# The first stage of a graph layer's preparation: x in two transfers, normalizing on ScalarE, one order of work for two chains of products

## The edit

- The loads of `src` and x, and the stores of brow and acc, are each two transfers, of 112 and of 13 partitions.
- `mask` gets memory of its own, in bfloat16.
- Mean and variance of x are taken behind the running sums, before the sums over partitions are used. A new tile `shift` holds -mean/std. ScalarE normalizes (Identity with scale and bias), three groups ahead of the transposes. `norms(0)` to `norms(4)` stand between the steps that make the places.
- Only groups 5 to 9 have two batches each beside them; a node has seven batches, 4 and 3. `on_act` is every second batch.
- The products nd of a node and their copy come after the first part of the next node's batches (`last`, `summed`), VectorE's xgT and tab (`finish`) after the first two batches of the next node; pre comes behind them. `sums_out` stores acc a node later.

```diff
+    EARLY = G // 2
+    NODE = ((4, 3),) * G
-        mask = xT[0:EP, :, :, :].rearrange("p g c n -> p (g c n)")[:, 0:G * EC].rearrange("p (g c) -> p g c", g=G)
+        mask = sb("mask", [EP, G, EC], BF16)
         def on_act(b):
-            return b % 5 in (1, 3, 4)
+            return b % 2 == 1
 # SyncE
-            sp.dma_start(keep["x"][:, :, :], a["x"].rearrange("(g p) d -> p g d", p=NG)).then_inc(x_in, 16)
+            x_by_group = a["x"].rearrange("(g p) d -> p g d", p=NG)
+            for p in (slice(0, 112), slice(112, NG)):
+                sp.dma_start(keep["x"][p, :, :], x_by_group[p, :, :]).then_inc(x_in, 16)
...
                 sp.wait_ge(row_pre, t + 1)
-                sp.dma_start(rows[:, 0:3 * MUL], brow[t % 2][:, :]).then_inc(row_out[t % 2], 16)
-                sp.wait_ge(acc_ready, t + 1)
-                sp.dma_start(rows[:, 3 * MUL:ROW], keep["acc"][:, t, :]).then_inc(row_out[t % 2], 16)
+                for p in parts:
+                    sp.dma_start(rows[p, 0:3 * MUL], brow[t % 2][p, :]).then_inc(row_out[t % 2], 16)
+                if t > 0:
+                    sums_out(t - 1)
+            sums_out(G - 1)
 # VectorE
             dve.tensor_copy(small[:, 0, :], rank[:, :, EC - 1]).then_inc(totals, 1)
+            dve.wait_ge(x_in, 32)
+            for t in range(G):
+                ins = dve.bn_stats(stats[:, t, :], keep["x"][:, t, :])
+            link(ins)
+            for t in range(G):
+                ins = dve.bn_aggr(mv[:, t, :], stats[:, t, :])
+            ins.then_inc(var_done, 1)
             dve.wait_ge(prefixed, 1)
...
+            dve.wait_ge(std_done, 1)
+            link(dve.reciprocal(rstd[:, :], std[:, :]))
+            dve.scalar_tensor_tensor(shift[:, :], mv[:, :, 0], -1.0, rstd[:, :], ALU.mult, ALU.mult).then_inc(norm_ready, 1)
...
             link(ins)
+            norms(0)
             link(dve.tensor_tensor(rank[:, 0:5, :], rank[:, 0:5, :], rank[:, 5:10, :], ALU.add))
+            norms(1)
...
-            dve.wait_ge(std_done, 1)
-            link(dve.reciprocal(rstd[:, :], std[:, :]))
-            for t in range(G):
-                dve.tensor_scalar(keep["acc"][:, t, :], keep["x"][:, t, :], mv[:, t, 0:1], rstd[:, t:t + 1],
-                                  ALU.subtract, ALU.mult).then_inc(xn_ready, 1)
-            for t in range(G):
-                batches(front_batches(t))
+            norms(EARLY - 1)
+            for t in range(EARLY, G):
+                batches(front_batches(t - EARLY))
                 norms(t)
...
-                batches(node_batches(t, 2))
             for t in range(G):
-                node(t)
+                first = node_batches(t, 0)
+                batches(first[0:2])
+                if t > 0:
+                    finish(t - 1)
+                batches(first[2:])
+                batches(node_batches(t, 1))
+            finish(G - 1)
 # ScalarE
-            act.wait_ge(parts_ready, 1)
+            act.wait_ge(norm_ready, 1)
+            def normed(t):
+                act.activation(keep["acc"][:, t, :], keep["x"][:, t, :], ACT.Identity, scale=rstd[:, t:t + 1],
+                               bias=shift[:, t:t + 1]).then_inc(xn_ready, 1)
+            for t in range(3):
+                normed(t)
             for t in range(G):
                 turned(t)
-                batches(front_batches(t))
+                if t + 3 < G:
+                    normed(t + 3)
+                if t == EARLY:
+                    act.wait_ge(parts_ready, 1)
+                if t >= EARLY:
+                    batches(front_batches(t - EARLY))
...
                 batches(node_batches(t, 0))
+                if t > 0:
+                    summed(t - 1)
                 act.wait_ge(pre_ps, t + 1)
 # TensorE, in node(t): p0 and g1, then
+                batches(node_batches(t, 0))
+                if t > 0:
+                    last(t - 1)
                 wait(pe, tab_done, t - 1)
                 for m in range(3):
                     pe.matmul(ps_pre[t % 2][:, m, :], xT[:, t, 1 + m, :], wpre1[:, :], start=True, stop=True)
...
                 ins.then_inc(pre_ps, 1)
-                batches(node_batches(t, 0))
...
                 batches(node_batches(t, 1))
-                batches(node_batches(t, 2))
+            def last(t):
                 pe.wait_ge(g_ready, 2 * t + 2)
```

More of the change, by code:

```diff
@@ L112, in prepare @@
         rstd = sb("rstd", [NG, G])
+        shift = sb("shift", [NG, G])
         eps_t = sb("eps_t", [NG, 1])
@@ L160, in prepare @@
         xn_ready = sem("xn_ready")
+        norm_ready = sem("norm_ready")
         split_hi = sem("split_hi")
@@ L189, in prepare @@
         row_pre = sem("row_pre")
+        sum_out = sem("sum_out")
         row_out = [sem(f"row_out{k}") for k in range(2)]
@@ L196, in node_batches @@
         def node_batches(t, part):
-            first = G * FRONT + sum(sum(n) for n in NODE[:t]) + sum(NODE[t][:part])
+            first = (G - EARLY) * FRONT + sum(sum(n) for n in NODE[:t]) + sum(NODE[t][:part])
             return range(first, first + NODE[t][part])
         def on_act(b):
-            return b % 5 in (1, 3, 4)
+            return b % 2 == 1
         def act_batches(n):
@@ L207, in _, with sums_out @@
         def _(sp):
-            sp.dma_start(a_int[:, :], a["src"].rearrange("(p c) -> p c", p=EP)).then_inc(a_in, 16)
-            sp.dma_start(keep["x"][:, :, :], a["x"].rearrange("(g p) d -> p g d", p=NG)).then_inc(x_in, 16)
+            edges_by_row = a["src"].rearrange("(p c) -> p c", p=EP)
+            for p in (slice(0, 112), slice(112, EP)):
+                sp.dma_start(a_int[p, :], edges_by_row[p, :]).then_inc(a_in, 16)
+            x_by_group = a["x"].rearrange("(g p) d -> p g d", p=NG)
+            for p in (slice(0, 112), slice(112, NG)):
+                sp.dma_start(keep["x"][p, :, :], x_by_group[p, :, :]).then_inc(x_in, 16)
+            def sums_out(t):
+                sp.wait_ge(acc_ready, t + 1)
+                for p in (slice(0, 112), slice(112, NG)):
+                    sp.dma_start(scratch["rows"][t * NG:(t + 1) * NG, :][p, 3 * MUL:ROW], keep["acc"][p, t, :]
+                                 ).then_inc(sum_out, 16)
             for t in range(G):
                 rows = scratch["rows"][t * NG:(t + 1) * NG, :]
+                parts = (slice(0, 112), slice(112, NG))
                 sp.wait_ge(row_pre, t + 1)
-                sp.dma_start(rows[:, 0:3 * MUL], brow[t % 2][:, :]).then_inc(row_out[t % 2], 16)
-                sp.wait_ge(acc_ready, t + 1)
-                sp.dma_start(rows[:, 3 * MUL:ROW], keep["acc"][:, t, :]).then_inc(row_out[t % 2], 16)
+                for p in parts:
[3 more added lines that the diff above has]
+            sums_out(G - 1)
             for k in range(2):
                 sp.wait_ge(row_out[k], 32 * (G // 2))
+            sp.wait_ge(sum_out, 32 * G)
         @block.gpsimd
@@ L255, in link, with norms @@
                 dve.wait_ge(dve_step, done[0])
-            dve.wait_ge(a_in, 16)
+            def norms(t):
+                dve.wait_ge(sq_ready, t + 1)
+                wait(dve, n1_sum, t)
+                dve.tensor_tensor(n1a[:, :], sq[t % 2][:, 0, :], sq[t % 2][:, 1, :], ALU.add).then_inc(sq_sum, 1)
+                dve.wait_ge(sq_sum, t + 1)
+                dve.tensor_tensor(n1s[:, t, :], n1a[:, :], sq[t % 2][:, 2, :], ALU.add).then_inc(n1_sum, 1)
+            dve.wait_ge(a_in, 32)
             link(dve.tensor_copy(a_f[:, :], a_int[:, :]))
@@ L285, in _ @@
             link(ins)
+            norms(0)
             link(dve.tensor_tensor(rank[:, 0:5, :], rank[:, 0:5, :], rank[:, 5:10, :], ALU.add))
+            norms(1)
             link(dve.tensor_tensor(rank[:, 0:2, :], rank[:, 0:2, :], rank[:, 2:4, :], ALU.add))
+            norms(2)
             link(dve.tensor_tensor(rank[:, 0, :], rank[:, 0, :], rank[:, 1, :], ALU.add))
             link(dve.tensor_tensor(pos_i[:, :], rank[:, 0, :], rank[:, 4, :], ALU.add))
+            norms(3)
             dve.tensor_scalar(part_i[:, 0, :], pos_i[:, :], 7, None, ALU.logical_shift_right)
@@ L355, in _, with finish @@
             link(dve.tensor_tensor(keep["w2"][:, 1, :], w2_raw[:, :], keep["w2"][:, 0, :].bitcast(F32), ALU.subtract))
-            def node(t):
-                batches(node_batches(t, 0))
[L359 to L362, removed]
+            def finish(t):
                 dve.wait_ge(g_ready, 2 * t + 2)
@@ L453, in node, with summed @@
                                bias=mv[:, t, 0:1]).then_inc(x_added, 1)
-                batches(node_batches(t, 2))
+            def summed(t):
                 act.wait_ge(nd_ps, t + 1)
@@ L460, in _ @@
                 node(t)
+            summed(G - 1)
         @block.tensor
@@ L534, in _ @@
                 node(t)
+            last(G - 1)
 def edges(nc, a, keep, scratch):
```

10 lines of the change are left out of this document (3 added, 7 removed).

## The program it belongs to

```python
x = _layernorm(x)                              # 1250 x 512
pre = irrep_linear(x, W_pre0, b_pre0, W_pre1)  # p0, p1
n1 = sqrt(sum(x1 * x1, -1) / 3)                # x0, x1 = split(x)
g = silu(concat([x0, n1]) @ W_g1 + b_g1) @ W_g2 + b_g2
x = irrep_linear(merge(g[:, :128], x1 * g[:, 128:, None]), W_nd0, b_nd0, W_nd1)
self_x = x
```

## Where the time went without the edit

| | before |
|---|---|
| median of three runs | 2033.65 us |
| the profiled execution's own time | 2030.58 us |
| its span | 2028.9 us |
| TensorE busy | 1887.0 us (93%) |
| VectorE busy | 1622.4 us (80%) |
| ScalarE busy | 1496.9 us (74%) |
| GpSimd busy | 1085.4 us (53%) |
| mean granted TensorE clock | 0.974 |

### Its profile

How to read it: one execution, slowest core, us unless ns; L and a number is a source line. 1 busy time by engine, 2 the same in 40 slices (tenths; PEclk the granted TensorE clock), 3 DMA queues, 4 the chain that set the end, 5 groups by cost and what they waited for, 6 DMA issues and landing times. The chain is left out here.

```text
span 2028.9 us, 40922 instructions
## 1 busy us (share of the span) xinstructions
PE 1887.0 (93%) x11147; PEld 1410.8 (70%) x11147; DVE 1622.4 (80%) x3904; ACT 1496.9 (74%) x4160; POOL 1085.4 (53%) x1094
## 2 busy tenths in 40 slices
PE   1777599999999999999999999998869999999997
PEld 1466366666666666666666666665669888988896
DVE  8966399999999999999999999999446444644462
ACT  2987599999999999999999999997435444544452
POOL 0000788888888888888888888884001111111110
PEclk9988799999999999999999999999979999999999
DMA  2011444555444444454444555551266777777773
GB/s 77 14 32 40 145 152 152 155 156 157 154 153 153 151 154 157 154 157 153 154 151 151 158 155 156 154 153 56 89 222 209 247 234 241 233 235 237 253 225 94
DMA packets 116412, 318.17 MB, mean 157 GB/s; under 512 B 17462, under 2 KB 66931, under 8 KB 116189
## 3 DMA queue, kind: packets, MB, share of 16 engines
q0 software_dynamic: 43232, 172.97, 28.3%
q1 hardware_dynamic: 70155, 141.42, 21.0%
q10 hardware_dynamic: 2802, 1.17, 0.3%
HBM read 277.04 MB, written 17.20 MB: 145 GB/s over the span
## 5 line engine op out<-in xcount | busy, mean ns | idle before, releaser
L625 POOL DMA_INDIRECT rec<-in_rec,ids x332 | 345.9, 1042 | 101.2 <-DVE feat L745 94.5
L636 POOL DMA_INDIRECT rows<-node_rows,rec x332 | 323.5, 974 | 78.0 <-issue 77.6
L645 POOL TENSOR_TENSOR v<-rows,w 128x384 f32<-128x384 f32 x332 | 328.5, 1017 | 31.8 <-DVE w L681 28.9
L916 PE MATMUL ps_sum<-feat,oh 128*125 128x512 f32 x664 | 340.4, 594 | 2.9 <-DVE w L737 2.9
L805 ACT ACTIVATE term<-rows,rec 128x128 f32<-128x128 f32 x996 | 323.6, 392 | 0.0
L745 DVE SCALAR_TENSOR_TENSOR feat<-feat,rec,v 128x128 f32<-128x128 f32 x996 | 287.2, 339 | 0.1
L1576 PE MATMUL ps_h<-xT,w 128*128 128x256 f32 x1920 | 250.0, 286 | 1.3 <-DVE w L1513 1.3
L1477 ACT ACTIVATE gate<-ps_h,raw 128x256 f32<-128x256 f32 (+1 forms) x136 | 58.5, 431 | 260.6 <-PE ps_h L1576 149.9
L1576 PEld LDWEIGHTS ps_h<-xT,w 128*128 128x128 f32 x1920 | 239.1, 190 | 14.7 <-issue 10.2
L904 PE MATMUL ps_f<-w,z 64*128 64x512 f32 x664 | 242.2, 444 | 2.0 <-issue 1.9
L907 PE MATMUL ps_s<-w,z 64*128 64x512 f32 x664 | 242.3, 444 | 0.0
(11 more groups left out here) (282 smaller groups left out, 4368.6 us busy)
## 6 DMA issues: line engine op xcount, KB each, us to landing
raw<-in_wc SPq DMA_DIRECT2D x136, 769.0 KB, 5.5
q0s<-tab SPq DMA_DIRECT2D x166, 125.0 KB
rec<-in_rec,ids POOLq DMA_INDIRECT x332, 3.5
rows<-node_rows,rec POOLq DMA_INDIRECT x332, 4.4
x<-in_x SPq DMA_DIRECT2D x1, 2500.0 KB
node_rows<-acc SPq DMA_DIRECT2D x10, 250.0 KB
out_x<-x SPq DMA_DIRECT2D x10, 224.0 KB
x_rows<-acc SPq DMA_DIRECT2D x10, 224.0 KB
```

Source lines behind the costliest of these rows:

```text
L625: pool.indirect_dma_start(out=rec[s % R][:, t, 0:REC], out_offset=None, in_=a["rec"], in_offset=bass.IndirectOffsetOnAxis(ap=keep["ids"][: ...
L636: pool.indirect_dma_start(out=rows[k][:, t, :], out_offset=None, in_=scratch["rows"], in_offset=bass.IndirectOffsetOnAxis(ap=rec[s % R][:, ...
L645: pool.tensor_tensor(v3[:, t, :, :], rows[k][:, t, 4 * MUL:ROW].rearrange("p (m u) -> p m u", m=3), w[:, t, MUL:2 * MUL].unsqueeze(1).to_b ...
L916: pe.matmul(ps_sum[:, :], oh[c][:, t, :], feat[:, t, 0:4 * MUL], start=(t == 0), stop=False)
```

## Measured

Faster: a run takes 1.3% less time than it did.

The changed kernel takes 2006.81 us (median of four runs) against 2032.91 (median of four runs of the kernel before, taken with them). The ratio is 0.9872, 95% interval 0.9855 to 0.9889: 1.1 to 1.5% faster, clear of noise. One of the changed kernel's four executions, at 2037.35 us with a granted clock of 0.960 against 0.975 to 0.978 in the others, was slow, and the ratios here leave such executions out. The forecast was 2008.

What follows compares the result with a forecast made beforehand. Prepare was taken as bound by VectorE's chain first, both engines nearly full next, then ScalarE in the nodes. Last store -24.2 and store -1.0 sum to -25.2: 2030.6 becomes 2005.4, 2008 against the median; range 1998 to 2019.

Steps and rivals of the forecast that it cites:

- Batches start at 37.3: First stage, VectorE's chain: terms summing to -4.4 us bring the first batch from 41.66 to 37.3.
- rival 3: First stage: x isn't earlier, not spreading or held by the weights; -12 us, 2021.5; 4 us with x at 20; chance 0.08.
- it lands at about 13 (with weights on the same engines, up to 16): First stage: x's load, issued at about 2 us, is there when wanted at 16.3, removing VectorE's wait of 1.05 us.
- First hT 21.1 us later: Second stage: five turns in place of ten, ScalarE finishing at 54.9; first hT at 58.4 instead of 77.87, -19.5 us.
- Node stage 121.1: Node stage: ScalarE bounds, 102.6 us busy plus 18.5 of waits, against 125.8 before; last store issued at 179.5.
- its 6 and 8: Node stage, ScalarE's waits: 5 x 1.2 = 6 us in even nodes, and 8 us for TensorE's fallen clock in four of five.
- The question is whether those ten are free there.: Node stage: ten batches postponed from the second stage, 15 us of its gain, fit into VectorE's 37.1 us of waiting.
- The store -1.0: End of prepare: the split last store moves its 256 KB in 0.9 us instead of 2.1, with about 0.25 for another issue.
- Sum -25.2: Whole of prepare: last store issued 24.2 us earlier and 1.0 us less behind it; 2030.6 becomes 2005.4 for the profiled execution.
- Rival 2: Node stage: ScalarE's waits stay at 21 us, TensorE late in both kinds of node; -20 to -23, 2012; chance 0.22.
- rival 1: Node stage: TensorE's clock stays up, waits 10.5 us instead of 18.5; -33.2, 2000; chance 0.14.
- Rival 4: Node stage: TensorE's clock stays at 0.5, counting from a mean clock under 0.63; +41.7 - 1.0, 2074; chance 0.04.

Runs made afterwards that it cites:

- weights_sp: The changed kernel with the 24 weight transfers issued from SyncE's queue behind x instead of from ScalarE's queue beside it; 2009.9 us, ratio 0.9868.
- sp_four_late: The changed kernel with weights behind x on SyncE's queue, four batches beside groups 5 to 9, six a node, and VectorE's step groups and w2 split late; 1993.3 us.
- front_four: The changed kernel with four batches beside each of groups 5 to 9 instead of two, and six instead of seven in a node; 1999.2 us, ratio 0.9844.
- stores_one: The changed kernel with the stores of brow and acc in one transfer of 125 rows each again; 2015.2 us, one run.

## Review

### Why the prediction was right

The forecast was 2008 for the median and 2005.4 for the profiled execution; they are 2006.8 and 2006.25. By its steps:

- **Batches start at 37.3: 41.05.** All of the 3.75 us is x. This is the case that rival 3 priced at 4 us ("With x at 20"), with a chance of 0.08 for the whole rival. The step that failed is "it lands at about 13 (with weights on the same engines, up to 16)". The rate of 283 GB/s was right while it lasted (258 to 299); that the engines would stay full at 85 to 147 GB/s behind it, was not worked out. The forecast's bound of 16 holds only with the weights out of the way (16.3 in weights_sp); beside them x landed at 18.3 to 20.0. The other terms hold: `src` 0.36 earlier at L285, 21.0 us from the statistics on, norms waiting 0.27 us in all, and the bfloat16 mask 2.44 and 4.71 us for ten, as in float32 (2.44 for L267, 4.71 for L283).
- **First hT 21.1 us later: 21.5.** (Two small slips stand in the working: five turns of 3.2 us are 16.0 and not 16.5, and 54.9 and 3.4 give 58.3; neither moves the sum by more than 0.1, as ScalarE's 54.9 sets it.)
- **Node stage 121.1: 120.85,** ScalarE 103.2 busy and 17.6 idle against 102.6 and 18.5. The sum is right, its pieces less so: node 0 held ScalarE for 5.0 us, which the forecast didn't have (VectorE's step groups stand ahead of node 0's first slot, as sp_four_late shows), the end 1.1 instead of 3.5, and the clock fell in five nodes instead of four. The other waits for nd and pre are 9.8 us against the 14 of its 6 and 8. That these errors cancel is luck.
- **"The question is whether those ten are free there."** They weren't. The forecast held them to fit into VectorE's 37.1 us of waiting; front_four shows that they cost 22.8 us in the nodes against 10.7 in front. The time came out right because ScalarE's work and waits were summed for seven batches a node, so the postponed 15 us were priced; what failed is the reason for postponing them. VectorE's idle time was no room, since half of those batches need ScalarE's slots, and nodes of seven leave ScalarE idle for 17.6 us where nodes of six leave it 6.3. Leaving the ten batches in front was no rival of the forecast, and it would have been 12.6 us better.
- **The order of the nodes.** The forecast used it to find the waits and gave it no price. It carries the change: without it the next block comes 25.0 us later (211.15), and nothing of the gain is left.
- **The store -1.0:** -1.6 in the trace, 2.4 by stores_one.
- **Sum -25.2:** the next block comes 21.9 us earlier, 3.3 less than forecast. 2.5 more lie in the code behind it, which the change doesn't touch and which scatters by 8 us between profiles. So the near hit of the total is part chance: the mechanism gives -22.

Rival 2 (waits as before, 21 us) and rival 1 (10.5) lie on either side of the 17.6 measured. Rival 4, a clock that stays at half, was far off (0.89); even the old order with seven batches, with a standstill of 2.3 us or more in every node, had 0.79, above the 0.63 from which that rival counts.

### What to carry to other kernels

Where two chains share in-order engines, place each product's consumer behind work that every engine has in hand: this carried the whole change (25 us). Let the bounding engine run far enough ahead: by their traces one more batch ahead brought 10.8 us and six batches a node instead of seven 12.6; whether the two add up was not tried. Idle time of an engine that isn't the bound (VectorE's 37 us here) is no room for work that also needs the bounding one. A load that has to be early wants its queue-mates behind it, not beside it.

### What the runs showed that was not expected

- Sixteen engines stayed fully busy from 14 to 20 us at 85 to 147 GB/s, while small pieces of the 24 weight transfers were under way beside the rest of x; up to 14 us they had moved 258 to 299.
- The clock: 18 unread matmuls a node, which are only more work for TensorE, shortened a stage by 17 us (146.9 to 130.2, clock 0.79 to 0.97).
- A wait's named releaser was not its cause: TensorE's 2.10 us on VectorE's tiles went away with one more batch's slots of ScalarE's ahead.
